# Attention values made with features in the rows, then turned to keys in the rows by quarters of the array

## The chip, the core and the metric

The kernel runs on one core of one Trainium2 chip. The metric is the device time of one execution in microseconds. The core has five engines that work side by side, each through its own instructions in their order, and that meet at semaphores: TensorE (PE in the profile; its weight loads are listed apart as PEld), VectorE (DVE), ScalarE (ACT), GpSimd (POOL) and SyncE (SP), which starts most transfers. PE writes its results to PSUM, eight banks of 512 fp32 columns on 128 partitions; the other engines read them from there and put them into SBUF, where PE's operands must lie.

## The reference

64 images of 3 x 96 x 96 are cut into 36 patches each; with a class token that makes 37 tokens of 256 features. Behind the token layer stand a transformer block (16 heads of 16 features, causal attention, a gated unit) and a mixture of 8 experts, each with a normalization ahead. Cut to the part that matters:

```python
q = (x @ wq).reshape(b, s, N_HEADS, HEAD_DIM)
k = (x @ wk).reshape(b, s, N_HEADS, HEAD_DIM)
v = (x @ wv).reshape(b, s, N_HEADS, HEAD_DIM)
...
probs = jax.nn.softmax(scores, axis=-1)
out = jnp.einsum('bhqk,bkhd->bqhd', probs, v).reshape(b, s, -1)
return out @ wo
```

The change is about `v`: for each image, a matrix with the 37 keys in the rows (partitions) and the 256 features in the columns.

## The kernel before

The images go through in four groups of 16 (592 tokens; `GT`), cut into five tiles of up to 128 tokens. A group has eight pairs of images (`PAIRS`). Two stages alternate. In the mix of group g (`mix_jobs`) the attention of its eight pairs runs, for each a score, two turns of the shares and two outputs (`out`), and beside it the gate of the expert layer for the group before. In the unit stage (`unit_jobs`) follow the merge of the heads (`wo`), the gated unit (`a2`, `glu`, `up`, `w2`), and, mingled in, the next group's patches and embeddings and its queries, keys (`a1`, `qk`, `qkT`) and values (`v`). Group 0's own are made in the head (`head_jobs`). After the last group come the rest of the gate and the experts.

Each entry of these lists is a job: PE fills one PSUM bank, another engine reads it. PE's order is the order of the lists, written by hand; ACT walks the same lists and takes up the kinds that are its own (`a1`, `qkT`, `v`, `glu`, `gate`, the shares), DVE and POOL have orders of their own. The class `Banks` hands the banks out in turn, six of them in the mix (0 to 3, 6 and 7; the scores have 4 and 5) and all eight elsewhere, so a job more in a list shifts the bank of every job behind it. Before it fills a bank, PE waits until the job that had it last has been read (`vacant_for`; the semaphore `bank_emptied` with the bank's number).

For the values, `a1T` holds the normalized tokens with features in the rows, `a1T[:, k, token]`, k = 0, 1. For each image PE takes 64 token columns (37 of the image and 27 of the next; `PITCH`) as the stationary operand and `wv_s[:, k, :]`, 256 columns, as the moving one. Two images share a pass, one in the upper 64 and one in the lower 64 columns of the array, so a tile is 128 rows by 64 columns. A group has four jobs of eight such fp32 matmuls, each job for two pairs, and ACT copies each bank of 512 columns to `V` (L1041). An fp32 matmul stands in the profile as two records of PE and of PEld, a transpose as one.

What follows the values: at the end of the unit stage come, in groups 1 and 2, one `slots` job (L895, small), then the four value jobs, then in the mix the turns `y` 0 to 2 of the gate's input (L714), the first score (mask L780, products L785), and the gate. The first score also needs POOL's masked keys (L1206), and these stand in POOL's queue behind the deviations of the last normalization, which DVE computes from `w2`'s last tile. In the attention, ACT takes the even heads of each pair's two outputs (L1059) and DVE adds the odd ones (L1427), which frees the two banks.

Of the kernel before, what the change touches and what calls it, by code (L numbers as in the profile page):

```python
# [14 lines left out]
P = 128  # L15
IMAGES, CH, SIDE, PATCH = 64, 3, 96, 16
GRID = SIDE // PATCH
# [113 lines left out]
def values(g):  # L131
    return [("v", g, i) for i in range(PAIRS // 2)]


def head_jobs():
    return (
        each_tile("embed", 0) + [("a1", 0, 0), ("a1", 0, 1), ("a1", 0, 2), ("qk", 0, 0), ("qk", 0, 1), ("qk", 0, 2), ("a1", 0, 3), ("a1", 0, 4)]
        + [("qkT", 0, 0), ("qk", 0, 3), ("qkT", 0, 1), ("qk", 0, 4), ("qkT", 0, 2), ("v", 0, 0), ("qkT", 0, 3), ("v", 0, 1), ("qkT", 0, 4),
           ("v", 0, 2), ("v", 0, 3)]
    )  # L140
# [61 lines left out]
def unit_jobs(g):  # L202
    fresh, late = g < LAST, 0 < g < LAST
    f = g + 1
    for t in range(NT):
        if late and t in (0, 2, 4):
            yield from channel(f, t // 2)
        if g == LAST and t == 2:
            yield ("out", g, 2 * PAIRS - 2)
            yield ("out", g, 2 * PAIRS - 1)  # L210
        yield ("wo", g, t)
    if g == LAST:
        yield ("logit", g - 1, NT - 1)
    if late:
        yield from (("embed", f, 0), ("embed", f, 1), ("embed", f, 2))
    elif fresh:
        yield ("embed", f, 3)
    yield from (("a2", g, 0), ("a2", g, 1), ("a2", g, 2))
    if late:
        yield ("embed", f, 3)  # L220
    if fresh:
        yield ("embed", f, 4)
    if g < LAST:
        yield from (("a2", g, 3), ("a2", g, 4))
    yield from unit_halves(g, 0)
    if g == LAST:
        yield from (("a2", g, 3), ("a2", g, 4))
    if g:
        yield ("pos", g - 1, 0)
    yield from unit_halves(g, 1)  # L230
    if fresh:
        yield from each_tile("a1", f)
        yield from (("qk", f, 0), ("qk", f, 1), ("qk", f, 2), ("w2", g, 0), ("qkT", f, 0), ("qk", f, 3), ("w2", g, 1), ("qkT", f, 1),
                    ("qk", f, 4), ("w2", g, 2), ("qkT", f, 2), ("qkT", f, 3), ("w2", g, 3), ("qkT", f, 4), ("w2", g, 4))
    else:
        yield from each_tile("w2", g)
    if g:
        yield ("slots", g - 1, 0)
    if f < GROUPS:
        yield from values(f)  # L240
# [69 lines left out]
def build(nc, x, tok_W, tok_b, cls_token, pos_enc, wq, wk, wv, wo, w1, w2, w3, ln1_g, ln1_b, ln2_g, ln2_b,  # L310
# [3 lines left out]
    with ctx:  # L314
# [45 lines left out]
        XC = PATCH * SIDE  # L360
        front = Area("front", 2 * XC + 2 * GRID * P + QK_RING * 2 * D + 2 * 2 * D + DM * (GT + PAST) + PK * D + NT * D + DM * 2 * D + DM * D)
        xin = front.cut(2 * XC).rearrange("p (b n) -> p b n", b=2)
        xp = front.cut(2 * GRID * P).rearrange("p (u w n) -> p u w n", u=2, w=GRID)
        qk = front.cut(QK_RING * 2 * D).rearrange("p (b n) -> p b n", b=QK_RING)
        swapped = front.cut(2 * 2 * D).rearrange("p (b n) -> p b n", b=2)
        a1T = front.cut(DM * (GT + PAST)).rearrange("p (k n) -> p k n", k=DM)
        WT = front.cut(PK * D).rearrange("p (k n) -> p k n", k=PK)
# [33 lines left out]
        yT = a2T  # L401
        hid_area = sb("hid", [P, FT * GT])
        hidT = hid_area[:].rearrange("p (f n) -> p f n", f=FT)
        gT = hidT[:, 0:GLU, :]
# [203 lines left out]
        def _(sp):  # L608
# [60 lines left out]

            full_of(sp, "v", LAST, PAIRS // 2 - 1)  # L670
            all_read(sp, "qkT", LAST, range(NT))
# [36 lines left out]
        def _(pe):  # L708
# [37 lines left out]
            def turn_queries(g, t):  # L746
# [5 lines left out]
                filled(mm, "qkT", g, t)  # L752

            def value(g, i):

                vacant_for(pe, "v", g, i)
                if i == 0:
                    all_read(pe, "a1", g, range(NT))
                if g == 0 and i == 0:
                    pe.wait_ge(setup_done, 1)  # L760
                to = bank("v", g, i)
                for p in range(2):
                    for k in range(DM):
                        for j in range(2):
                            a = (4 * i + 2 * p + j) * SEQ
                            mm = pe.matmul(to[PITCH * j:PITCH * (j + 1), p * D:(p + 1) * D], a1T[:, k, a:a + PITCH], wv_s[:, k, :],
                                           start=(k == 0), stop=(k == DM - 1), skip_group_check=True)
                filled(mm, "v", g, i)

# [29 lines left out]
            def attend(g, i):  # L799
                pair, j = i // 2, i % 2  # L800
                vacant_for(pe, "out", g, i)
                if i == 0:
                    all_read(pe, "v", g, range(PAIRS // 2))
                if j == 0:
# [93 lines left out]
            def do(kind, g, i):  # L898
# [14 lines left out]
                elif kind == "qkT":  # L913
                    turn_queries(g, i)
                elif kind == "v":
                    value(g, i)
                elif kind == "score":
# [90 lines left out]
        def _(act):  # L1008
# [30 lines left out]
            def value(g, i):  # L1039
                full_of(act, "v", g, i)  # L1040
                emptied(act.activation(V[:, 2 * i:2 * i + 2, :].rearrange("p a n -> p (a n)"), bank("v", g, i), ACT.Copy), "v", g, i)  # L1041

# [47 lines left out]
            def do(kind, g, i):  # L1090
# [8 lines left out]
                elif kind == "qkT":  # L1099
                    queries(g, i)  # L1100
                elif kind == "v":
                    value(g, i)
# [80 lines left out]
        def _(pool):  # L1183
# [52 lines left out]
            pool.memset(minus_half[:], -0.5)  # L1236
            pool.memset(a1T[:, :, GT:], 0.0)
            pool.memset(qT[:, :, GT:], 0.0)
# [555 lines left out]
```

## Time and profile before

| | us |
|---|---|
| median of 3 runs (649.0 to 649.86) | 649.39 |
| the profiled execution, its own time | 649.55 |
| its span, from the first to the last instruction | 647.6 |
| PE busy (PEld 423.4) | 574.6, 89% |
| DVE busy | 362.2, 56% |
| ACT busy | 226.8, 35% |
| POOL busy | 175.9, 27% |
| value matmuls (L766), 256 records | 29.0 |
| their copies by ACT (L1041), 16 | 9.6 |
| gate (L861), 256 records | 72.3 |
| gated unit's first half (L838), 352 records | 89.3 |

Matmuls overlap in the pipeline, so the mean of one record is longer than its share of the busy time: the busy time divided by the count tells the rate, the mean the time from start to end. A row of the timeline merges instructions of one line that follow each other: its start, its length, the engine, the line, the operands and the count. In brackets stands the idle time ahead of it and what ended it.

### The profile page before, as it was taken

The page shows a single profiled execution, that of the slowest core. Times are in us where ns is not written, and L with a number is a line of the kernel's source. Part 1 is how long each engine was busy: PE and PEld are TensorE (multiplying, and loading weights), DVE is VectorE, ACT ScalarE, POOL GpSimd, SP SyncE. Part 2 cuts the span into 40 slices and gives each one's busy share as a digit, 9 for nine tenths or more (in the row PEclk, how much of TensorE's full clock was granted, in tenths as well). Part 3 has the DMA queues.
Part 4 walks back from the last instruction along what each step waited for, and adds up shares of the span by engine and source line. Part 5 has one row for each costly group of instructions (what it writes and reads, how often), then busy time and mean ns, then how long its engine had stood idle before and what let it go on. Part 6 is the DMA issues. An engine that isn't in the chain of part 4 may idle for free. (4 is left out here: it accounts for less than half of the span.)

```text
span 647.6 us, 11534 instructions
## 1 busy us (share of the span) xinstructions
PE 574.6 (89%) x4405; PEld 423.4 (65%) x4405; DVE 362.2 (56%) x989; ACT 226.8 (35%) x537; POOL 175.9 (27%) x229
## 2 busy tenths in 40 slices
PE   2298979999999999999999999999999899896580
PEld 2274557776767788757667787767677678685230
DVE  1126377676457754794486565854776646434230
ACT  2101455423156532231474423322754221540130
POOL 5003455412246203123263131133452300100112
PEclk9577989999999999999999999999999999998686
DMA  9480120000000010030100100101910029403100
GB/s 242 102 274 1 37 74 3 2 1 1 21 19 2 2 37 1 9 105 1 39 1 3 37 1 2 39 1 39 348 44 1 3 62 365 169 2 126 61 3 6
DMA packets 23225, 36.94 MB, mean 57 GB/s; under 512 B 2598, under 2 KB 18696, under 8 KB 23167
## 3 DMA queue, kind: packets, MB, share of 16 engines
q1 hardware_dynamic: 20418, 34.19, 16.9%
q10 hardware_dynamic: 1774, 1.49, 0.7%
q0 software_dynamic: 976, 0.47, 0.5%
q8 instruction: 38, 0.62, 0.4%
q14 instruction: 19, 0.16, 0.1%
HBM read 30.99 MB, written 5.59 MB: 56 GB/s over the span
## 5 line engine op out<-in xcount | busy, mean ns | idle before, releaser
L838 PE MATMUL ps<-a2T,glu_area 128*128 128x296 f32 x352 | 89.3, 414 | 2.8 <-ACT a2T L1017 2.8
L838 PEld LDWEIGHTS ps<-a2T,glu_area 128*128 128x128 f32 x352 | 66.3, 190 | 23.0 <-issue 3.0
L861 PE MATMUL ps<-a2T,gate_area 128*128 128x296 f32 x256 | 72.3, 422 | 1.9 <-ACT a2T L1014 1.9
L871 PE MATMUL ps<-gate_area,hid 128*128 128x256 f32 (+1 forms) x320 | 73.1, 383 | 0.0
L1214 POOL TENSOR_TENSOR mix<-mix,share 128x592 f32<-128x592 f32 x32 | 40.1, 1254 | 106.9 <-DVE share L1420 106.9
L871 PEld LDWEIGHTS ps<-gate_area,hid 128*128 128x128 f32 (+1 forms) x320 | 57.1, 182 | 11.5
L1190 POOL TENSOR_SCALAR var_eps<-mv 128x3 f32<-128x3 f32 (+1 forms) x32 | 7.6, 238 | 207.0 <-DVE mv L1338 207.0
L733 PE MATMUL ps<-front,hid 128*128 128x256 f32 (+1 forms) x240 | 56.0, 390 | 0.8 <-issue 0.7
L861 PEld LDWEIGHTS ps<-a2T,gate_area 128*128 128x128 f32 x256 | 45.6, 190 | 16.7 <-issue 5.4
L850 PE MATMUL ps<-glu_area,hid 128*128 128x256 f32 (+1 forms) x240 | 54.4, 379 | 0.0
L733 PEld LDWEIGHTS ps<-front,hid 128*128 128x128 f32 (+1 forms) x240 | 44.1, 187 | 11.1 <-issue 2.5
L850 PEld LDWEIGHTS ps<-glu_area,hid 128*128 128x128 f32 (+1 forms) x240 | 43.2, 182 | 11.6 <-issue 4.5
L1050 ACT ACTIVATE mix<-ps 128x512 f32<-128x512 f32 x64 | 34.8, 599 | 40.7 <-PE ps L796 40.5
L1206 POOL TENSOR_TENSOR mix<-mix,con 128x296 f32<-128x296 f32 x64 | 45.7, 735 | 0.0
L1479 DVE SCALAR_TENSOR_TENSOR hid<-act_area 128x296 f32<-128x296 f32 x64 | 34.9, 545 | 14.6 <-ACT act_area L1087 14.6
L1086 ACT ACTIVATE act_area<-ps,gate_exp_bias 128x296 f32<-128x296 f32 x64 | 32.4, 507 | 27.7 <-PE ps L861 26.3
L743 PE MATMUL ps<-front 128*128 128x512 f32 (+1 forms) x80 | 39.0, 628 | 1.1 <-ACT front L1017 1.0
L1198 POOL TENSOR_TENSOR front<-front 128x512 f32<-128x512 f32 (+1 forms) x20 | 26.1, 1305 | 50.7 <-DVE front L1399 50.7
L1410 DVE TENSOR_REDUCE top<-ps 128x16 f32<-128x592 f32 x32 | 24.3, 761 | 22.9 <-PE ps L785 22.9
L1418 DVE TENSOR_REDUCE total<-mix 128x16 f32<-128x592 f32 x32 | 24.6, 770 | 21.3 <-ACT mix L1045 20.9
L1072 ACT ACTIVATE act_area<-ps 128x296 f32<-128x296 f32 x40 | 16.7, 418 | 56.0 <-PE ps L838 56.0
L722 PE MATMUL ps<-con,front 96*128 96x96 f32 x144 | 17.2, 278 | 20.3 <-DVE front L1359 19.9
(183 smaller groups left out, 932.2 us busy)
## 6 DMA issues: line engine op xcount, KB each, us to landing
front<-in_x SPq DMA_DIRECT2D x11, 576.0 KB, 5.6
front<-in_L_ffn_exp_wi SPq DMA_DIRECT2D x3, 1024.0 KB, 11.0
front<-in_L_ffn_exp_wo SPq DMA_DIRECT2D x3, 1024.0 KB, 12.6
mix<-in_L_ffn_exp_wi SPq DMA_DIRECT2D x3, 1024.0 KB, 10.0
mix<-in_L_ffn_exp_wo SPq DMA_DIRECT2D x3, 1024.0 KB, 12.4
glu_area<-in_L_attn_w SPq DMA_DIRECT2D x3, 640.0 KB, 7.2
token_rows<-y SPq DMA_DIRECT2D x3, 528.0 KB, 3.1
gate_area<-in_L_ffn_gate_wi SPq DMA_DIRECT2D x1, 1024.0 KB, 9.6
```

Of the source, the lines that this page charges most:

```text
L733: mm = pe.matmul(bank("embed", g, t)[0:n, 0:D], patT[:, k, a:a + n], WT[:, k, :], start=(k == 0), stop=(k == PK - 1))
L743: mm = pe.matmul(bank("qk", g, t)[0:n, :], a1T[:, k, a:a + n], wqk_s[:, k, :], start=(k == 0), stop=(k == DM - 1))
L838: mm = pe.matmul(bank(kind, g, i)[:, 0:HALF], w[:, k, :], a2T[:, k, n * HALF:(n + 1) * HALF], start=(k == 0), stop=(k == DM - 1))
L850: mm = pe.matmul(bank("w2", g, t)[0:n, 0:D], gT[:, f, a:a + n], w2_s[:, f, :], start=(f == 0), stop=(f == GLU - 1))
L861: mm = pe.matmul(bank("gate", g, i)[:, 0:HALF], gwi_s[:, k, f * P:(f + 1) * P], yT[:, k, n * HALF:(n + 1) * HALF], start=(k == 0), stop=(k ...
L871: mm = pe.matmul(bank("logit", g, t)[0:n, 0:D], hidT[:, f, a:a + n], gwo_s[:, f, :], start=(f == 0), stop=(f == FT - 1))
L1050: emptied(act.activation(probsT[:, p % 2, r, :], bank("turn", g, 2 * p + r), ACT.Copy), "turn", g, 2 * p + r)
L1086: act.activation(ex[:, i % 3, :], bank("gate", g, i)[:, 0:HALF], ACT.Exp, bias=gate_exp_bias[:, f:f + 1])
L1198: pool.tensor_tensor(qk[0:n, t % QK_RING, :], qk[0:n, t % QK_RING, :], swapped[0:n, t % 2, :], ALU.add).then_inc(qk_ready, 1)
L1206: last = pool.tensor_tensor(kx[:, i % 2, m, :, :], kT[:, m:m + 1, i * 2 * SEQ:(i + 1) * 2 * SEQ].to_broadcast([P, 4, 2 * SEQ]), con[:, C_H ...
L1214: pool.tensor_tensor(probs[:, s % 3, :, 0:SEQ], probs[:, s % 3, :, 0:SEQ], share[:, s % 2, :].rearrange("p (h a) -> p h a", a=1).to_broadc ...
L1479: dve.scalar_tensor_tensor(hidT[:, f, n * HALF:(n + 1) * HALF], ex[:, i % 3, :], LA, lin[:, i % 3, :], ALU.subtract, ALU.min).then_inc(hid ...
```

## The change

`wv_s` becomes the stationary operand. A new job `vT` (four a group) makes values with features in the rows: for feature half m and token half h, two matmuls with 128x128 weights and 296 dense token columns; ACT copies each result to `vT`, in the last two of the eight blocks of `hid`, which are free at that time. Then PE turns them to keys in the rows: `vT` is taken by quarters, 64 features by 64 token columns, as the stationary operand, with a 64x64 piece of the identity as the moving one. Two feature halves (r, the row half) and two images (j, the column half) make the four quarters of the array. Such a quarter's results go to bank r, so that PE's `value` fills two banks at once, with 32 matmuls, for four pairs; it is called twice a group. ACT's four copies of 512 columns stay, with another order of columns.

The lists change with it: `vT` stands among the query turns in the head, and in the unit stage two `vT` jobs come ahead of the last `w2` job and two behind it. `a1T` loses its padding, `hid` gains it. SP waits for the last `vT` in place of the last value before it loads the first expert weights.

```diff
 def values(g):
-    return [("v", g, i) for i in range(PAIRS // 2)]
+    return [("v", g, i) for i in range(4)]
...
-        + [("qkT", 0, 0), ("qk", 0, 3), ("qkT", 0, 1), ("qk", 0, 4), ("qkT", 0, 2), ("v", 0, 0), ("qkT", 0, 3), ("v", 0, 1), ("qkT", 0, 4),
-           ("v", 0, 2), ("v", 0, 3)]
+        + [("qkT", 0, 0), ("qk", 0, 3), ("vT", 0, 0), ("qkT", 0, 1), ("qk", 0, 4), ("vT", 0, 1), ("qkT", 0, 2), ("vT", 0, 2), ("qkT", 0, 3),
+           ("vT", 0, 3), ("qkT", 0, 4)] + values(0)
...
-                    ("qk", f, 4), ("w2", g, 2), ("qkT", f, 2), ("qkT", f, 3), ("w2", g, 3), ("qkT", f, 4), ("w2", g, 4))
+                    ("qk", f, 4), ("w2", g, 2), ("qkT", f, 2), ("qkT", f, 3), ("w2", g, 3), ("qkT", f, 4), ("vT", f, 0), ("vT", f, 1),
+                    ("w2", g, 4), ("vT", f, 2), ("vT", f, 3))
...
-            full_of(sp, "v", LAST, PAIRS // 2 - 1)
+            full_of(sp, "vT", LAST, 3)
...
+                for k in range(DM):
+                    mm = pe.matmul(bank("vT", g, i)[:, 0:HALF], wv_s[:, k, m * P:(m + 1) * P], a1T[:, k, h * HALF:(h + 1) * HALF], start=(k == 0), stop=(k == DM - 1))
+                filled(mm, "vT", g, i)
+
+            def value(g, i):
+
+                for r in range(2):
+                    vacant_for(pe, "v", g, 2 * i + r)
+                if i == 0:
+                    all_read(pe, "vT", g, range(4))
+                for p in range(4):
+                    for m in range(DM):
                         for j in range(2):
-                            a = (4 * i + 2 * p + j) * SEQ
-                            mm = pe.matmul(to[PITCH * j:PITCH * (j + 1), p * D:(p + 1) * D], a1T[:, k, a:a + PITCH], wv_s[:, k, :],
-                                           start=(k == 0), stop=(k == DM - 1), skip_group_check=True)
-                filled(mm, "v", g, i)
+                            a = m * GT + (2 * (4 * i + p) + j) * SEQ
+                            for r in range(2):
+                                own = slice(64 * r, 64 * r + 64)
+                                mm = pe.matmul(bank("v", g, 2 * i + r)[PITCH * j:PITCH * (j + 1), (2 * p + m) * 64:(2 * p + m + 1) * 64], vT[own, a:a + PITCH], ident[own, own],
+                                               start=True, stop=True, skip_group_check=True)
...
+            def feature_values(g, i):
+                full_of(act, "vT", g, i)
+                emptied(act.activation(vT[:, i * HALF:(i + 1) * HALF], bank("vT", g, i)[:, 0:HALF], ACT.Copy), "vT", g, i)
```

On PE, at the end of group 0's unit stage, before (L850 is the last `w2` job, L766 the values, L714 the turns of `y`; in brackets the semaphores waited for):

```order
L850 MATMUL ps<-glu_area,hid 80x256 [waits bank_emptied7]
L850 MATMUL ps<-glu_area,hid 80x256 x5
L766 MATMUL ps<-front 64x256 [waits bank_emptied6,bank_emptied7,bank_emptied5,bank_emptied0,bank_emptied4]
L766 MATMUL ps<-front 64x256 x7
...
L766 MATMUL ps<-front 64x256 [waits bank_emptied3]
L766 MATMUL ps<-front 64x256 x7
L714 MATMUL ps<-con,y 128x128 [waits y_ready,bank_emptied0]
...
L714 MATMUL ps<-con,y 128x128 [waits y_ready,bank_emptied1]
```

and after (L765 is `vT`, L865 the last `w2` job, L780 the turn by quarters, L717 the turns of `y`):

```order
L765 MATMUL ps<-front 128x296 [waits bank_emptied4]
...
L865 MATMUL ps<-glu_area,hid 80x256 [waits bank_emptied5]
...
L765 MATMUL ps<-front 128x296 [waits bank_emptied7]
L765 MATMUL ps<-front 128x296
L780 MATMUL ps<-con,hid 64x64 [waits bank_emptied4,bank_emptied6,bank_emptied3,bank_emptied7,bank_emptied1,bank_emptied0]
L780 MATMUL ps<-con,hid 64x64 x31
L780 MATMUL ps<-con,hid 64x64 [waits bank_emptied3,bank_emptied2]
L780 MATMUL ps<-con,hid 64x64 x31
L717 MATMUL ps<-con,y 128x128 [waits y_ready,bank_emptied2]
...
L717 MATMUL ps<-con,y 128x128 [waits y_ready,bank_emptied3]
```

The turns of `y` had banks 0 and 1, which the first two of the four value jobs had filled; they now have banks 2 and 3, which the second half of the turn fills just ahead.

On PE, at the turn from group 0's attention to its merge, before (L812 is an output of the attention, L828 a merge):

```order
L812 MATMUL ps<-mix 32x74 [waits bank_emptied3,bank_emptied2,bank_emptied0]
L812 MATMUL ps<-mix 32x74 x7
L812 MATMUL ps<-mix 32x74 [waits bank_emptied1]
L812 MATMUL ps<-mix 32x74 x7
L828 MATMUL ps<-wo_s,attnT 128x256 [waits bank_emptied6,bank_emptied7,unit_weights_in,bank_emptied2]
```

and after (L827 and L843 are the same two):

```order
L827 MATMUL ps<-mix 32x74 [waits bank_emptied1,bank_emptied0,bank_emptied6]
L827 MATMUL ps<-mix 32x74 x7
L827 MATMUL ps<-mix 32x74 [waits bank_emptied7]
L827 MATMUL ps<-mix 32x74 x7
L843 MATMUL ps<-wo_s,attnT 128x256 [waits bank_emptied2,bank_emptied3,unit_weights_in,bank_emptied6]
```

The last two outputs stood in banks 0 and 1 and the first merge in bank 2; now the outputs stand in banks 6 and 7 and the merge in bank 6, which the output two jobs ahead has just filled.

On PE, at the turn from group 2's attention to the next group's patches, before (L722 is a patch turn):

```order
L812 MATMUL ps<-mix 32x74 [waits bank_emptied2,bank_emptied1]
L812 MATMUL ps<-mix 32x74 x7
L812 MATMUL ps<-mix 32x74 [waits bank_emptied3]
L812 MATMUL ps<-mix 32x74 x7
L722 MATMUL ps<-con,front 128x96 [waits bank_emptied6,xp_ready]
```

and after (L725):

```order
L827 MATMUL ps<-mix 32x74 [waits bank_emptied2,bank_emptied1]
L827 MATMUL ps<-mix 32x74 x7
L827 MATMUL ps<-mix 32x74 [waits bank_emptied3]
L827 MATMUL ps<-mix 32x74 x7
L725 MATMUL ps<-con,front 128x96 [waits bank_emptied2,xp_ready]
```

The first two patch turns had banks 6 and 7 and now have banks 2 and 3, those of the last two outputs. In group 1 it is the third and fourth patch turn (banks 6 and 7) that have the banks of the last two outputs.

## Rows read from the trace of the kernel before

**Rows 1.** windows: length, busy us of PE, PEld, DVE, ACT, POOL; clock, DMA

```profile
172.80:183.30 10.50, 10.50 (x86) 7.00 (x85) 4.26 (x11) 2.92 (x7) 3.62 (x6) 1.00 0.18 59
...
183.30:307.30 124.00, 121.94 (x938) 92.60 (x936) 82.14 (x223) 50.41 (x123) 36.10 (x45) 1.00 0.08 21
```

**Rows 2.** timeline, end of group 0: start, length, engine, line, operands, count

```profile
172.80 2.76 PE L850 MATMUL ps<-glu_area,hid 128*80 128x256 f32 x12
...
175.49 7.15 PE L766 MATMUL ps<-front 128*64 128x256 f32 x64
...
182.57 0.88 PE L714 MATMUL ps<-con,y 128*128 128x128 f32 x6
...
183.28 0.41 PE L780 MATMUL ps<-mask_bf,ident_bf 128*128 128x296 bf16 x2
```

**Rows 3.** timeline, end of group 1, with slots between

```profile
307.34 2.76 PE L850 MATMUL ps<-glu_area,hid 128*80 128x256 f32 x12
...
309.94 0.37 PE L895 MATMUL ps<-digits,attnT 128*128 128x4 bf16 x9
...
318.30 0.41 PE L780 MATMUL ps<-mask_bf,ident_bf 128*128 128x296 bf16 x2
```

**Rows 4.** timeline, end of the head: value jobs to first score

```profile
70.01 1.95 PE L766 MATMUL ps<-front 128*64 128x256 f32 x16
...
71.89 0.66 PE L751 MATMUL ps<-con,front 128*128 128x128 f32 x4
...
74.36 0.50 PE L751 MATMUL ps<-con,front 80*128 80x80 f32 x4
...
74.79 3.69 PE L766 MATMUL ps<-front 128*64 128x256 f32 x32
...
78.41 0.42 PE L780 MATMUL ps<-mask_bf,ident_bf 128*128 128x296 bf16 x2
```

**Rows 5.** groups by line and shape: count | busy us, mean ns

```profile
L838 PE MATMUL ps<-a2T,glu_area 128*128 128x296 f32 x352 | 89.3, 414 | 2.8 <-ACT a2T L1017 2.8
...
L1072 ACT ACTIVATE act_area<-ps 128x296 f32<-128x296 f32 x40 | 16.7, 418 | 56.0 <-PE ps L838 56.0
```

**Rows 6.** timeline: two ACT copies of whole banks in a row

```profile
115.13 1.09 ACT L1050 ACTIVATE mix<-ps 128x512 f32<-128x512 f32 x2
```

**Rows 7.** groups by line and shape: the small tiles of TensorE

```profile
L785 PE MATMUL ps<-mix 64*64 64x148 f32 x512 | 24.2, 304 | 0.0
...
L812 PE MATMUL ps<-mix 37*32 37x74 f32 x1024 | 16.5, 229 | 0.4 <-ACT mix L1050 0.4
```

**Rows 8.** timeline: one score job; full-array matmuls of few columns

```profile
78.76 0.74 PE L785 MATMUL ps<-mix 64*64 64x148 f32 x16
...
271.42 1.04 PE L880 MATMUL ps<-sel,ones 128*128 128x32 f32 x8
...
272.32 0.40 PE L881 MATMUL ps<-selcum,ones 128*128 128x40 f32 x2
```

**Rows 9.** timeline, POOL: masked keys of two pairs, group 0's end

```profile
178.30 2.70 POOL L1206 TENSOR_TENSOR mix<-mix,con 128x296 f32<-128x296 f32 x4
```

**Rows 10.** timeline, from attention to the merge, group 0

```profile
116.81 4.58 PE L828 MATMUL ps<-wo_s,attnT 128*128 128x256 f32 x20
...
117.46 0.50 DVE L1427 SCALAR_TENSOR_TENSOR attnT<-ps,con,mix 128x74 f32<-128x74 f32 x2 [0.39 <-ACT mix L1059]
```

**Rows 11.** timeline, from attention to the patches, group 1

```profile
238.26 1.21 PE L722 MATMUL ps<-con,front 96*128 96x96 f32 x12
...
239.25 0.47 DVE L1427 SCALAR_TENSOR_TENSOR attnT<-ps,con,mix 128x74 f32<-128x74 f32 x2
...
239.31 1.92 PE L828 MATMUL ps<-wo_s,attnT 128*128 128x256 f32 x8
```

**Rows 12.** timeline, from attention to the patches, group 2

```profile
373.25 1.21 PE L722 MATMUL ps<-con,front 96*128 96x96 f32 x12
...
374.24 0.47 DVE L1427 SCALAR_TENSOR_TENSOR attnT<-ps,con,mix 128x74 f32<-128x74 f32 x2
```

More of the change, by code:

```diff
@@ L360, in build @@
         XC = PATCH * SIDE
-        front = Area("front", 2 * XC + 2 * GRID * P + QK_RING * 2 * D + 2 * 2 * D + DM * (GT + PAST) + PK * D + NT * D + DM * 2 * D + DM * D)
+        front = Area("front", 2 * XC + 2 * GRID * P + QK_RING * 2 * D + 2 * 2 * D + DM * GT + PK * D + NT * D + DM * 2 * D + DM * D)
         xin = front.cut(2 * XC).rearrange("p (b n) -> p b n", b=2)
@@ L365, in build @@
         swapped = front.cut(2 * 2 * D).rearrange("p (b n) -> p b n", b=2)
-        a1T = front.cut(DM * (GT + PAST)).rearrange("p (k n) -> p k n", k=DM)
+        a1T = front.cut(DM * GT).rearrange("p (k n) -> p k n", k=DM)
         WT = front.cut(PK * D).rearrange("p (k n) -> p k n", k=PK)
@@ L401, in build @@
         yT = a2T
-        hid_area = sb("hid", [P, FT * GT])
-        hidT = hid_area[:].rearrange("p (f n) -> p f n", f=FT)
+        hid_area = sb("hid", [P, FT * GT + PAST])
+        hidT = hid_area[:, 0:FT * GT].rearrange("p (f n) -> p f n", f=FT)
+        vT = hid_area[:, GLU * GT:]
         gT = hidT[:, 0:GLU, :]
@@ L752, in turn_queries @@
                 filled(mm, "qkT", g, t)
-            def value(g, i):
-                vacant_for(pe, "v", g, i)
+            def feature_values(g, i):
+                m, h = i // 2, i % 2
+                vacant_for(pe, "vT", g, i)
                 if i == 0:
                     all_read(pe, "a1", g, range(NT))
[L759 to L763, printed above, removed]
-                        for j in range(2):
-                            a = (4 * i + 2 * p + j) * SEQ
-                            mm = pe.matmul(to[PITCH * j:PITCH * (j + 1), p * D:(p + 1) * D], a1T[:, k, a:a + PITCH], wv_s[:, k, :],
-                                           start=(k == 0), stop=(k == DM - 1), skip_group_check=True)
-                filled(mm, "v", g, i)
+                    if g == 0:
+                        pe.wait_ge(setup_done, 1)
+                for k in range(DM):
[8 more added lines that the diff above has]
+                    for m in range(DM):
+                        for j in range(2):
+                            a = m * GT + (2 * (4 * i + p) + j) * SEQ
[3 more added lines that the diff above has]
+                                               start=True, stop=True, skip_group_check=True)
+                                if (p, m, j) == (3, DM - 1, 1):
+                                    filled(mm, "v", g, 2 * i + r)
             def score(g, i):
@@ L802, in attend @@
                 if i == 0:
-                    all_read(pe, "v", g, range(PAIRS // 2))
+                    all_read(pe, "v", g, range(4))
                 if j == 0:
@@ L914, in do @@
                     turn_queries(g, i)
-                elif kind == "v":
-                    value(g, i)
+                elif kind == "vT":
+                    feature_values(g, i)
+                elif kind == "v" and i % 2 == 0:
+                    value(g, i // 2)
                 elif kind == "score":
@@ L1040, in value, with feature_values @@
                 full_of(act, "v", g, i)
-                emptied(act.activation(V[:, 2 * i:2 * i + 2, :].rearrange("p a n -> p (a n)"), bank("v", g, i), ACT.Copy), "v", g, i)
+                own = V[:, 4 * (i // 2):4 * (i // 2) + 4, :].rearrange("p a (m r c) -> p a m r c", m=DM, r=2)[:, :, :, i % 2, :]
+                emptied(act.activation(own, bank("v", g, i).rearrange("p (a m c) -> p a m c", a=4, m=DM), ACT.Copy), "v", g, i)
+            def feature_values(g, i):
+                full_of(act, "vT", g, i)
+                emptied(act.activation(vT[:, i * HALF:(i + 1) * HALF], bank("vT", g, i)[:, 0:HALF], ACT.Copy), "vT", g, i)
             def powers(g, s):
@@ L1100, in do @@
                     queries(g, i)
+                elif kind == "vT":
+                    feature_values(g, i)
                 elif kind == "v":
@@ L1236, in _ @@
             pool.memset(minus_half[:], -0.5)
-            pool.memset(a1T[:, :, GT:], 0.0)
+            pool.memset(hid_area[:, FT * GT:], 0.0)
             pool.memset(qT[:, :, GT:], 0.0)
```

## The prediction

> **What bounds the kernel now.** I read the windows by stage first. From group 0's last sums to the first score of group 1, TensorE (PE) is busy for the whole 10.50 us, and in the 124.00 us of group 1 behind it for 121.94 us, with the clock granted at 1.00, its 2.4 GHz level [rows 1]. ACT has 2.92 us of work in the 10.50. So PE sets the time in these stages, and what PE saves or waits there reaches the end almost whole. Next I read the timeline around the value jobs. In group 0 the last w2 job (L850) starts at 172.80, the values (L766) at 175.49, the y turns at 182.57 and the first score (L780) at 183.28: 10.48 us from the w2 job to the score [rows 2]. With the slots job between, in groups 1 and 2, the same way takes 318.30 - 307.34 = 10.96 [rows 3]; group 2 repeats it within 0.01.
>
> **The values themselves.** Today's values cost PE 182.57 - 175.49 = 7.08 us a group [rows 2], and in the head 1.88 us for the first job (70.01 to 71.89), the same for the second, which ends at 74.36, and 3.62 for the last two (74.79 to 78.41), 7.4 in all [rows 4]. Each fp32 matmul shows as two records. The change puts two things in their place. The feature-row values, vT, are 8 matmuls a group of L838's shape, 16 records; L838 takes 89.3/352 = 0.254 us a record [rows 5]: 4.06 us. The turn to key rows is 64 matmuls, 128 records, of 64x64 quarters with 64 moving columns, a shape that the trace does not have. The nearest rows bound it. The score's 64x64 quarters move 148 columns; 16 records last 0.74 us and one 0.30, so they start (0.74 - 0.30)/15 = 0.029 us apart [rows 7, 8], which 64/148 of the columns makes 0.0125. The attention outputs (L812, 74 columns) cost 16.5/1024 = 0.016 a record [rows 7]. Weights bound it too: with 32 columns and fewer moving, L880's eight records start (272.32 - 271.42)/8 = 0.112 apart whatever they move [rows 8], the load of 128 weight columns; 64 columns would be 0.056, and a quarter of that with four quarters at work is 0.014. I take 0.014, 1.8 us a group; the ends are 0.0125 and 0.029, 1.6 and 3.7 us. So PE's own work falls from 7.08 to 4.06 + 1.8 = 5.9 us: 1.2 a group, 4.8 in all, if nothing waits.
>
> **A rule that speaks against it.** The Trainium skill (TensorE: Matmul & The Clock Gate, The mechanism) says that weight loads overlap matmuls in flight only where the row group differs. By it the two quarters on the same rows would load in turn, and the time would be that of the second rival. The score's four quarters, two to a row half, do start 0.029 apart, a quarter of 148 columns' double pass, so the trace does not show this turn-taking at 148 columns; at 64 no run here shows it.
>
> **The new waits at the end of a group.** PE now waits twice for ACT's copies. First, the turn cannot start before ACT has copied the last vT out: 0.414 - 0.254 = 0.16 us for the matmul's tail, 0.42 for a 296-column copy as L1072's [rows 5], some 0.1 of hand-overs, 0.7 in all. Second, the order of the changed program shows that the first two y turns now go into the banks of the third and fourth value copies, two jobs back, where before they were four jobs back. Two ACT copies of 512 columns take 1.09, so they start 0.49 apart and one lasts 0.60 [rows 6]. From the w2 job's old start in group 0: vT 4.06 and w2 2.69 make 6.75; the copy, 7.45; the first half of the turn, 0.9, and 0.2 of tail, 8.55; the fourth copy starts 3 x 0.49 later and ends at 10.6; the last two y turns, two thirds of the old 0.71 [rows 2], put the score at 11.15. Before it was 10.48: **+0.7**. In groups 1 and 2 the slots job (309.94 - 307.34 = 2.60 behind the w2 start [rows 3]) stands inside the wait for the copy, so 2.60 takes the place of 2.69: some 11.06 against 10.96, **+0.1** each. The copies thus eat the whole saving there.
>
> What is moved past: w2's last job starts two vT jobs, 2.0 us, later, and with it the sum, the statistics and POOL's masked keys. Those of the first pair were done half through 178.30 to 181.00, at 179.65 [rows 9]; 2.0 later they are still 2 us ahead of the score. ACT's four vT copies, 1.7 us, stand in its queue where nobody else waits. SP's wait before the expert weights moves from the last value to the last vT, so these loads start some 3 us earlier; I cost that at nothing, since their tiles are dead by then and nobody waits for them there, and bound it at 0.1 either way. The smaller `front` and the memset on `hid` cost nothing that I can find.
>
> **The head.** There the vT jobs stand between the query turns, and the last query turn (74.36 to 74.79, 0.43 us [rows 4]) lies between the last vT and the turn. So 7.4 goes, and 4.06, 1.8, 0.1 for the first weights and 0.25 of uncovered copy come: **-1.2**. No y follows, and DVE, ACT and POOL all idle towards the first score, so the score comes that much earlier.
>
> **Banks elsewhere.** The four added jobs a group turn the ring of PSUM banks. At three places a job falls on the bank of an attention output that was filled two to four jobs before, and must wait for DVE's combination of the last pair (L1427). In group 0 the first merge starts at 116.81; DVE's first half is done at 117.46 + 0.25, so it would start at 117.76: **+0.95** [rows 10]. DVE's sums follow the merge, so that chain moves too. In group 1 the third patch turn would start two jobs behind 238.26, at 238.79; the output is free at 239.25 + 0.24 and 0.05 of hand-over: **+0.75** [rows 11]. In group 2 the first patch turn starts at 373.25; its bank comes free at 374.24 + 0.24 + 0.05: **+1.3** [rows 12].
>
> **The sum.** -1.2 + 0.95 + 0.7 + 0.75 + 0.1 + 1.3 + 0.1 = +2.7 us. The profiled execution took 649.55 (its span of 647.6 and 1.95 around it), so 652.25; it stood 0.16 above the median of the runs, 649.39, so I predict **652.1**.
>
> **Rivals.** *Lost time is absorbed.* PE has 124.00 - 121.94 = 2.06 us of idle left in a group [rows 1]. If the waits at the three bank turns only move into it, their 3.0 us vanish and the rest is -0.3: 649.1. For it: part of that idle waits for DVE's and POOL's normalizations. Against: those chains begin with PE's merges, which are late by the same time.
>
> *Weights load in turn.* If two quarters on the same rows take turns, a record costs 0.112/4 = 0.028, near the score's 0.029, and the turn 3.6 us: the head loses 1.8 of its gain. In the three later groups the last two copies start when the second half is filled, so the score comes 1.65 later: 3 x 1.65 + 1.8 = 6.8 more, 658.9. Against: L812's 0.016 a record with four quarters on one row half.
>
> *The copies do not hold PE* (the other side, faster). If ACT empties the value banks before PE asks, all of PE's saved work counts: 4 x 1.2 = 4.8, 644.6 (649.39 - 4.8) if the bank turns are free as well. It decides from the point at which four copies, 0.49 apart, fit into the second half of the turn, 0.9 us; 1.5 does not fit.
>
> **How the numbers follow.** Forecast 0.62 (650.3 to 654), absorbed 0.20, weights in turn 0.13, faster 0.05. The range of 648.9 to 654.5 takes in the first two and leaves out the others. A measurement of this kernel can tell about 0.2%, 1.3 us, from no change. Slower by more: 0.58 of the forecast's 0.62 and the 0.13, 0.71; within: 0.04 + 0.20 = 0.24; faster: 0.05.
>
> **What would show it.** In the profile after: vT near 0.254 a record; 64 turn records of one half in about 0.9 us (1.8 for weights in turn); PE idle before the y turns, ended by ACT's value copies, about 0.8 us in each of three groups; idle of 0.95, 0.75 and 1.3 before the first merge, a patch of group 2 and a patch of group 3, ended by the same combination of the odd heads; the first score of group 0 at about 77.2. I am wrong if PE stands still at none of these, or if the turn's records are 0.03 apart.

## The result and the profile after

The changed kernel takes 654.47 us (median of five runs beside the kernel before), against 649.39: a ratio of 1.0072, 95% interval 1.0047 to 1.0098. It is slower. Its profiled execution took 653.32 us with a span of 651.4; that of before took 649.55 with 647.6. So the two traces account for +3.8 us; the medians are 5.1 apart, and the interval of the ratio, which is +3.1 to +6.4 us, holds both. The forecast was +2.7.

The waits of TensorE (PE) in the changed kernel: what was waited for, us in all, how often, the longest. In the new line numbers L780 is the turn, L717 the y turns, L843 the merge, L725 the patch turns, L800 the score.

```profile
PE ps L717 <- ACT mix L1059: 2.2, 3, 0.7
PE ps L725 <- DVE attnT L1451: 2.0, 2, 1.3
...
PE ps L800 <- issue: 1.3, 1, 1.3
PE ps L843 <- DVE attnT L1451: 0.9, 1, 0.9
PE ps L780 <- ACT hid L1063: 0.9, 2, 0.6
```

All five are new, and four of them are waits that the prediction named. A sixth new line of the list, L754 <- POOL front, 1.4 us, is left out: it stands ahead of the changed jobs, and the run with the bank ring alone (below), whose head is that of the kernel before, has it too, with 2.3. The timeline shows where they stand, and the first scores of the groups (L795) show what they do to the end.

```profile
74.60 2.10 PE L780 MATMUL ps<-con,hid 64*64 64x64 f32 x128 [0.32 <-ACT hid L1063]
76.62 0.42 PE L795 MATMUL ps<-mask_bf,ident_bf 128*128 128x296 bf16 x2
76.98 0.73 PE L800 MATMUL ps<-mix 64*64 64x148 f32 x15
79.01 0.34 PE L800 MATMUL ps<-mix 64*64 64x148 f32 x1 [1.30 <-issue]
...
81.03 0.42 PE L795 MATMUL ps<-mask_bf,ident_bf 128*128 128x296 bf16 x2 [0.54 <-DVE mix L1436]
...
117.55 4.58 PE L843 MATMUL ps<-wo_s,attnT 128*128 128x256 f32 x20 [0.92 <-DVE attnT L1451]
...
180.90 2.10 PE L780 MATMUL ps<-con,hid 64*64 64x64 f32 x128 [0.60 <-ACT hid L1063]
182.10 2.07 ACT L1059 ACTIVATE mix<-ps 128x512 f32<-128x512 f32 x4 [1.35 <-PE ps L780]
183.73 1.15 PE L717 MATMUL ps<-con,y 128*128 128x128 f32 x6 [0.74 <-ACT mix L1059]
184.82 0.41 PE L795 MATMUL ps<-mask_bf,ident_bf 128*128 128x296 bf16 x2
...
241.17 0.69 PE L725 MATMUL ps<-con,front 96*128 96x96 f32 x6 [0.69 <-DVE attnT L1451]
...
320.90 0.41 PE L795 MATMUL ps<-mask_bf,ident_bf 128*128 128x296 bf16 x2
...
377.25 1.18 PE L725 MATMUL ps<-con,front 96*128 96x96 f32 x12 [1.33 <-DVE attnT L1451]
...
457.48 0.41 PE L795 MATMUL ps<-mask_bf,ident_bf 128*128 128x296 bf16 x2
```

Two rows of the kernel before that were not among those shown, the second score of group 0 and the first of group 3:

```profile
81.21 0.42 PE L780 MATMUL ps<-mask_bf,ident_bf 128*128 128x296 bf16 x2 [0.57 <-DVE mix L1412]
...
453.61 0.41 PE L780 MATMUL ps<-mask_bf,ident_bf 128*128 128x296 bf16 x2
```

With [rows 2, 3, 4] this gives the account, after minus before at each of these scores:

| start of | before | after | difference | gained since the line above |
|---|---|---|---|---|
| score 0, group 0 | 78.41 | 76.62 | -1.79 | |
| score 1, group 0 | 81.21 | 81.03 | -0.18 | +1.61 |
| score 0, group 1 | 183.28 | 184.82 | +1.54 | +1.72 |
| score 0, group 2 | 318.30 | 320.90 | +2.60 | +1.06 |
| score 0, group 3 | 453.61 | 457.48 | +3.87 | +1.27 |

From there the difference stays. The changed kernel's second profiled execution (the next section) gives +0.68 at the second score of group 0 (81.89) and then +1.73, +1.06 and +1.27 (185.69, 321.77, 458.35): the steps from group to group repeat within 0.01, while the head differs by 0.86 between two executions of one program.

What the values and the turn cost by themselves, from the groups by line (busy us, mean ns of one record):

```profile
L765 PE MATMUL ps<-front 128*128 128x296 f32 x64 | 17.7, 414 | 0.0
...
L780 PE MATMUL ps<-con,hid 64*64 64x64 f32 x512 | 8.4, 219 | 1.2 <-ACT hid L1063 0.9
```

That is 4.4 and 2.1 us a group. The first figure counts tails under which the next job already runs: from start to start, in group 1, the values take 2.04 and 1.99 us (309.65 to 311.69 and 314.28 to 316.27), 4.03 in all, and the turn in the head 2.02 (74.60 to 76.62).

### The profile page after: what moved, and what is told of

Read it like the earlier page. It is cut to its first block and busy times, and to the rows that moved or that the text cites. A ratio compares the mean times of both kernels' runs of the same rounds, so it can differ in the third digit from the quotient of the medians.

```text
span 651.4 us, 12207 instructions
## 1 busy us (share of the span) xinstructions
PE 571.2 (88%) x4725; PEld 426.0 (65%) x4725; DVE 362.6 (56%) x989; ACT 233.2 (36%) x553; POOL 176.3 (27%) x229
## 5 line engine op out<-in xcount | busy, mean ns | idle before, releaser
L865 PE MATMUL ps<-glu_area,hid 128*128 128x256 f32 (+1 forms) x240 | 54.4, 379 | 0.0
L865 PEld LDWEIGHTS ps<-glu_area,hid 128*128 128x128 f32 (+1 forms) x240 | 43.4, 182 | 12.0 <-issue 4.4
L746 PE MATMUL ps<-front 128*128 128x512 f32 (+1 forms) x80 | 37.3, 606 | 0.8 <-ACT front L1034 0.7
L725 PE MATMUL ps<-con,front 96*128 96x96 f32 x144 | 17.8, 281 | 21.4 <-DVE front L1383 17.9
L811 PE MATMUL ps<-con,mix 128*128 128x128 f32 x256 | 34.5, 279 | 0.0
```

Source lines behind the costliest of these rows:

```text
L746: mm = pe.matmul(bank("qk", g, t)[0:n, :], a1T[:, k, a:a + n], wqk_s[:, k, :], start=(k == 0), stop=(k == DM - 1))
L811: mm = pe.transpose(bank("turn", g, i)[:, j * P:(j + 1) * P], src, ident)
L865: mm = pe.matmul(bank("w2", g, t)[0:n, 0:D], gT[:, f, a:a + n], w2_s[:, f, :], start=(f == 0), stop=(f == GLU - 1))
```

## The experiments

Each kernel was timed beside the kernel before on the same chip, unless a single time is named. Before had a median of 650.63 us beside the first four (to the load of pixels), of 650.68 beside the moved merges, the 64 small matmuls and the two kernels with y first, and of 650.30 beside the last.

**The changed kernel again.**

> The changed kernel as it is, once more, as the yardstick for the runs beside it. If the profiled execution told all of it, it stands 3.8 us above the kernel before (653.3 against 649.6 in the two profiled executions); if the median did, 5.1 us. In its trace the TensorE stall of 1.30 us inside the first score burst of group 0, put down to 'issue', should be there again if it belongs to the program, and be gone or elsewhere if it was an accident of one execution.

Measured: 654.70, ratio 1.0069 (1.0044 to 1.0093). The stall in the first score burst is there again, 1.35 us long; it belongs to the program. The profiled execution took 653.76, 0.9 below the median.

```profile
79.88 0.34 PE L800 MATMUL ps<-mix 64*64 64x148 f32 x1 [1.35 <-issue]
...
81.89 0.43 PE L795 MATMUL ps<-mask_bf,ident_bf 128*128 128x296 bf16 x2 [0.54 <-DVE mix L1436]
```

**The bank ring alone.** The kernel before, values as before, with

```diff
             self.jobs[(kind, g, i)] = (bank, self.uses[bank])
             self.uses[bank] += 1
+            if kind == "v" and i == 3:
+                self.turn += 4
```

> The kernel before, with its values made as before; only the counter that deals out the PSUM banks is advanced by four behind the last value job of each group, as the four added jobs of the change advance it. So wo(0,0), patch(2,2) and patch(3,0) meet the same freshly filled banks as in the changed kernel, while no turn, no extra copy and no wait of y for a value copy is there. Theory (three bank waits cost what they show in the trace of the changed kernel, 0.92, 0.69 and 1.33 us, and each reaches the end): 2.9 us slower than before, about 652.3. Rival (a wait there is absorbed by TensorE's later idle time): within 0.5 us of before. What the turn itself adds or saves is then the difference to the changed kernel.

Measured: 654.49, ratio 1.0057 (1.0037 to 1.0076), +3.7 us (2.4 to 4.9), about as slow as the changed kernel itself. The wait list has the two patch waits, and the timeline has the merge:

```profile
PE ps L724 <- DVE attnT L1429: 2.0, 2, 1.3
...
PE ps L830 <- DVE attnT L1429: 0.9, 1, 0.9
```

```profile
116.65 0.52 PE L814 MATMUL ps<-mix 37*32 37x74 f32 x32 [0.39 <-ACT mix L1052]
118.09 6.27 PE L830 MATMUL ps<-wo_s,attnT 128*128 128x256 f32 x20 [0.92 <-DVE attnT L1429]
```

The rival that lets the waits be absorbed falls: it allowed 0.5 us. The theory's 2.9 us lie inside the interval. In the trace the ways from group 0's second score to group 1's first, and from there to the first scores of groups 2 and 3, are 2.67, 0.91 and 1.22 us longer than before, against waits of 0.92, 0.69 and 1.33: each wait reaches the next group nearly whole, and a surplus of some 1.7 us stands in the first way. Its place is the second row. The merge's 20 records take 6.27 us here, against 4.58 before [rows 10] and after. The windows show what goes with it (length, busy us and counts of PE, PEld, DVE, ACT and POOL, PE's granted clock, DMA share, GB/s):

```profile
116.00:117.50 1.50, 0.78 (x63) 0.46 (x43) 0.50 (x2) 0.99 (x4) 0.00 (x0) 1.00 0.06 11
117.50:119.00 1.50, 0.91 (x2) 0.75 (x3) 0.49 (x2) 0.21 (x1) 0.00 (x0) 0.74 0.00 0
119.00:120.50 1.50, 1.50 (x5) 1.22 (x4) 0.39 (x1) 0.00 (x0) 0.00 (x0) 0.50 0.00 0
```

PE stood idle for 1.3 of the 2.1 us from 116.0 to 118.1, and then the granted clock stood at 0.50, the 1.2 GHz level, while the first part of the merge ran.

**The changed kernel with its banks turned.** The counter is advanced at the start of each section, so that no job meets a bank still being copied out:

```diff
+            self.turn += (1, 0, 1, 4)[g]
             self.section(mix_jobs(g), MIX_BANKS)
+            self.turn += (3, 4, 6, 0)[g]
             self.section(unit_jobs(g), ALL_BANKS)
```

> The changed kernel with the bank counter advanced by a few at the start of each section, so that wo(0,0), the y turns and the patches no longer land on a bank whose last filling is being copied out; all work is the same. Theory: the waits of 0.92, 0.69, 1.33 and three times 0.74 us go, 5.2 us in all, so some 5 us faster than the changed kernel, 648 to 649.5, at or just below the kernel before. Rival (it is the turn and its copies that cost, and another wait ends the idle time instead): no more than 1 us faster than the changed kernel.

Measured: 649.57, ratio 0.9978 (0.9963 to 0.9993): 5.1 us below the changed kernel and slightly below the kernel before. The waits of L717, L725 and L843 are gone. One of them came back in part: the y copies stand on ScalarE (ACT) behind the four value copies, and the first gate job waits for them.

```profile
182.48 0.87 PE L719 MATMUL ps<-con,y 128*128 128x128 f32 x6
...
184.81 3.23 PE L878 MATMUL ps<-a2T,gate_area 128*128 128x296 f32 x12 [0.53 <-ACT a2T L1033]
```

So the edit to the arithmetic was a small gain, and the loss came with the numbering of its jobs.

**The load of pixels moved.** SyncE waits for the first score before it issues the third load for group 1:

```diff
+            full_of(sp, "score", 0, 0)
             load_next(1, 2)
             load_next(2, 0)
```

> The changed kernel; only the third 0.58 MB load of pixels for group 1 is issued after the first score burst of group 0 (SyncE waits for that bank to be filled) rather than at 72.5 us. In the trace of the changed kernel TensorE's 16 KB instruction fetch started at 76.52 us, as the last packets of that load left, and the stall of 1.30 us ended at 79.01. Theory (the fetch stood behind the load): the fetch starts earlier, at about 75, the stall goes, group 0's later scores start 1.3 us earlier and the end comes 1 to 1.3 us earlier. Rival (the turn simply uses up instructions faster than any fetch brings them): the stall stays and the time is that of the changed kernel within 0.4 us.

Measured: 655.59, ratio 1.0061 (1.0038 to 1.0084), no gain that can be told. In the trace the stall shrinks, but does not go:

```profile
75.58 2.10 PE L781 MATMUL ps<-con,hid 64*64 64x64 f32 x128 [0.32 <-ACT hid L1064]
...
79.20 0.34 PE L801 MATMUL ps<-mix 64*64 64x148 f32 x1 [0.50 <-issue]
...
81.21 0.42 PE L796 MATMUL ps<-mask_bf,ident_bf 128*128 128x296 bf16 x2 [0.54 <-DVE mix L1437]
```

From the start of the turn to the second score it is 5.63 us, against 6.43 after. The 16 KB packet on the instruction queue (q8) starts at 76.60 here, 1.02 us behind the turn's start, and in the changed kernel at 76.52, 1.92 us behind it, where the load's packets run until then. The transfers of the changed kernel from 70 to 84 us, in 40 slices of 0.35, show the load up to the 19th and the next instruction packet alone in the 31st; the row of the queue from 76.5 to 77.5 has the first one (7.1% of 16 engines' 1.0 us, 1.14 us on one engine):

```profile
DMA  0000000000297589833000000000001000000000
GB/s 0 0 0 0 0 0 0 0 0 0 53 228 158 158 351 404 211 88 82 0 0 0 0 0 0 0 0 0 0 0 47 0 0 0 23 0 0 0 0 0
...
q8 instruction: 1, 0.02, 7.1%
```

Both theories hold a part: the fetch stood behind the load for 0.9 us, and without the load it is still too slow for the turn. Why the median did not follow isn't shown: in this one execution the merge at 117.73 took 6.17 us, which would cover the gain, but how many of the seven had such a merge is not on record.

**Only the merges moved.** The counter jumps ahead of wo(0,0) and by the rest of 24 behind wo(0,4):

```diff
+                if (kind, g, i) == ("wo", 0, 0):
+                    self.turn += 6
+                if (kind, g, i) == ("embed", 1, 3):
+                    self.turn += 18
                 bank = ring[self.turn % len(ring)]
```

> The changed kernel with only the five wo jobs of group 0 moved on to other PSUM banks (the bank counter jumps by 6 ahead of them and by 18 behind them, so that every later job has the bank it had); y and the patches still wait. In two traced executions the changed kernel's wait of 0.92 us ahead of wo(0,0) was followed by wo at the granted clock 1.0 (4.58 us for its 20 matmuls), in the executions of two experiments by a fall to 0.5 for 3.41 us (6.17 and 6.27 us). Theory (the wait is what lets the clock fall there, in a part of the executions): the wait goes, no fall at that place, and the median comes down by more than the 0.92 us itself, by 1 to 2.6 us. Rival (the fall has nothing to do with the wait): the median comes down by 0.9 us or less, and falls of the clock at about 118 us are to be found here too.

Measured: 653.57, ratio 1.0041 (1.0025 to 1.0057), 1.1 us below the changed kernel's 654.70. That is the wait and little more, and the intervals overlap, so the times don't decide. The traces of all runs do better. The 0.92 us wait ahead of wo(0,0) stands in six of them: the merge takes 4.58 us in three and 6.14, 6.17 and 6.27 in the other three. It is absent in six, the kernel before included, and there the merge takes 4.56 to 4.58 in every one; here:

```profile
117.46 4.58 PE L847 MATMUL ps<-wo_s,attnT 128*128 128x256 f32 x20
```

This points to the wait as what makes a fall of the clock at this place possible, in half of the executions seen, at 1.6 to 1.7 us. It is indicated and not shown: were the wait without influence, three falls among twelve executions would still all meet the six with the wait in 1 case of 11 (20 of 220). Such falls are not tied to it alone: in this run and in the last one of this section one stands in group 3, behind PE's wait of 1.95 us for a2T, which is in the other runs without it.

**The instruction stream shifted.** Small matmuls ahead of the first work, while PE waits for weights:

```diff
+            for _ in range(64):
+                pe.matmul(bank("wt", 0, 0)[0:32, 0:8], ident[0:32, 0:32], ident[0:32, 0:8], start=True, stop=True, skip_group_check=True)
             pe.wait_ge(tokw_in, 16)
```

> The changed kernel with 64 small 32x32 matmuls more (128 instructions with their weight loads) on TensorE while it waits for the token weights at the start; their output is overwritten. It moves every later instruction by half of a 16 KB fetch (256 instructions of 64 bytes). Theory (the stall of 1.30 to 1.35 us in the first score burst is the wait for the next 16 KB of instructions, which the dense turn used up): the stall moves by about 64 matmuls of the stream, so out of the first score burst to an earlier place, into the turn itself, or shrinks below 0.5 us. Rival (the stall belongs to the place: score, its operand or the load): it stays inside the first score burst, 15 matmuls behind its start, at 1.3 us.

Measured: one time, 655.54. The stall stayed behind the 15th record:

```profile
78.28 0.73 PE L800 MATMUL ps<-mix 64*64 64x148 f32 x15
80.03 0.28 PE L800 MATMUL ps<-mix 64*64 64x148 f32 x1 [1.02 <-issue]
```

It decides nothing, by a mistake of mine: an fp32 matmul is two weight loads and two matmul records, so 64 of them are 256 instructions, a whole 16 KB, and the shift brings every boundary back to its place. With 32:

> The changed kernel with 32 small matmuls ahead on TensorE. In the run with 64 the trace shows 128 weight loads and 128 matmul records for them, 256 instructions in all, which is a whole 16 KB fetch and not half of one, so the stall had to stay where it was whatever causes it. 32 make 128 instructions. In the changed kernel the stall comes after the turn's 128 matmul records, two of the mask and 15 of the first score. Theory (the end of a 16 KB piece of instructions, reached too fast after the turn began): the stall leaves the first score burst; the end of the piece now lies some 64 matmul records earlier, near record 80 of the 128 of the turn, so the gap is to be seen there, or is gone if that piece was fetched in time. Rival (it belongs to the score burst): 1.0 to 1.35 us idle behind the 15th matmul of the first score again.

Measured: one time, 653.72 (before beside it 649.22). The stall has left the score, which now runs through, and the second score comes 4.83 us after the turn's start, held only by VectorE (DVE):

```profile
76.03 2.09 PE L780 MATMUL ps<-con,hid 64*64 64x64 f32 x128 [0.32 <-ACT hid L1065]
78.05 0.43 PE L795 MATMUL ps<-mask_bf,ident_bf 128*128 128x296 bf16 x2
78.41 0.74 PE L800 MATMUL ps<-mix 64*64 64x148 f32 x16
...
80.86 0.42 PE L795 MATMUL ps<-mask_bf,ident_bf 128*128 128x296 bf16 x2 [0.57 <-DVE mix L1438]
```

A 16 KB packet had come in at 65.81, ten microseconds ahead. So the stall belongs to the place in the instruction stream, not to the score. From the first to the second score it is 2.81 us here, against 2.80 before [rows 4] and 4.41 in the changed kernel: the stall costs 1.6 us there. The time did not come down with it: in this execution the first score starts at 78.05, later than in both profiled executions of the changed kernel (76.62 and 77.43).

**y ahead of the turn.** Banks turned (other numbers, since the order changed), and the y turns and copies ahead of the value turn and its copies:

```diff
+            self.turn += (3, 0, 0, 5)[g]
             self.section(mix_jobs(g), MIX_BANKS)
+            self.turn += (4, 6, 3, 2)[g]
...
-    if f < GROUPS:
-        yield from values(f)
...
         yield from (("y", g - 1, 0), ("y", g - 1, 1), ("y", g - 1, 2))
+        yield from values(g)
...
                         do("y", g - 1, t)
+                    for job in values(g):
+                        do(*job)
```

> The changed kernel with its bank counter advanced so that no job lands on a bank still being copied out (as the earlier run with turned banks), and besides with the three y turns ahead of the value turn on TensorE, and ScalarE's y copies ahead of the value copies. In the run with turned banks TensorE still waited 0.60 us for the last copy of the features in group 0 (0.1 in the others) and 0.53 us for a y copy that stood behind four value copies (in each of three groups). Theory (these two waits are on the path): y's 0.9 us lies under the 0.60, the gate no longer waits, and the time is 1 to 2 us below the run with turned banks, 647.5 to 648.5, clearly below the kernel before. Rival (the next wait, that of score for its keys, takes their place): no more than 0.4 us below the run with turned banks.

Measured: 647.91, ratio 0.9959 (0.9942 to 0.9975), 2.8 us below before and 1.7 below the turned banks alone; that second step fits the theory, but the two intervals overlap. The second score of group 0, and behind it the end of the group, which runs through:

```profile
82.11 0.43 PE L796 MATMUL ps<-mask_bf,ident_bf 128*128 128x296 bf16 x2 [0.54 <-DVE mix L1439]
...
180.24 0.82 PE L718 MATMUL ps<-con,y 128*128 128x128 f32 x6
181.00 2.10 PE L781 MATMUL ps<-con,hid 64*64 64x64 f32 x128
183.14 0.41 PE L796 MATMUL ps<-mask_bf,ident_bf 128*128 128x296 bf16 x2
...
184.15 3.26 PE L877 MATMUL ps<-a2T,gate_area 128*128 128x296 f32 x12
...
317.43 0.48 PE L801 MATMUL ps<-mix 64*64 64x148 f32 x7
318.43 0.59 PE L801 MATMUL ps<-mix 64*64 64x148 f32 x9 [0.52 <-issue]
```

The last two rows are a second stall of the same kind, in the first score of group 2; there, too, a 16 KB packet on q8 had just come (316.04 to 316.99). It came with the order of this run: the kernel before and the changed kernel run through at this place, and so does the last run of this section, which has this order and a shifted stream. And the profiled pair is not 2.8 us apart for the edit alone: at the second score of the last group this kernel is 1.1 us ahead, and the other 1.7 come behind it, where from the last score to the end (492.08 before, 490.98 here) it takes 153.85 us and the kernel before 155.56. The run with the bank ring alone, which is the kernel before in that stretch, took 153.85 there as well.

**And the load later.** The same with SyncE's wait for the first score:

> The same, and besides the third load of pixels for group 1 behind the first score burst. Moving that load alone shortened the stall in the first score burst from 1.35 to 0.50 us, while the median of the whole did not come down. Theory (the head of group 0 has slack behind its second score, since TensorE waits there for pixel copies): the same time as without the later load, within 0.5 us. Rival (the 0.85 us reach the end): 0.85 us faster.

Measured: 646.97, ratio 0.9946 (0.9925 to 0.9966), the fastest here. The stall is 0.32 us. The trace is 0.50 us ahead of the other at the second score of group 0 (81.61 and 82.11), another half microsecond ahead behind the first score of group 2, where the other's stall of 0.52 stood, and keeps most of it to the end (its span is 644.0, the other's 644.8). The median is 0.94 lower, which fits the rival; the two intervals overlap, so this step is indicated and not shown.

```profile
79.60 0.34 PE L802 MATMUL ps<-mix 64*64 64x148 f32 x1 [0.32 <-issue]
```

**y first, with the 32 small matmuls.**

> The run with the y turns first (banks turned, y ahead of the value turn), with the 32 small matmuls ahead that took the fetch stall out of the first score burst; the load of pixels is where the change has it. Theory (the 1.1 us of the stall reach the end as far as the second score's next wait, for VectorE's share of the first score, allows, which began 0.6 us after TensorE was done in the run with 32 alone): about 0.6 us below the run with y first alone (647.9), so 647.3, like the run with the later load (647.0), and below the kernel before. Rival (pixel copies set the later scores of group 0): the time of the run with y first alone, within 0.3 us.

Measured: 647.46, ratio 0.9947 (0.9924 to 0.9970), twelve runs from 644.88 to 652.79. That is 0.45 below y first alone, between the theory's 0.6 and the rival's 0.3, and the intervals overlap: the times don't decide. The profiled one is the slowest of them, and shows the stall where the shift put it, behind record 83 of the turn:

```profile
76.38 1.46 PE L781 MATMUL ps<-con,hid 64*64 64x64 f32 x83 [0.32 <-ACT hid L1066]
80.72 0.92 PE L781 MATMUL ps<-con,hid 64*64 64x64 f32 x45 [2.87 <-issue]
```

The instruction packet that came at 65.81 in the run before with 32 started at 78.17 here, at the end of the load of pixels. Why one execution asks for it early and another late stays open; no run here tells it.

## Why the prediction was right, and where its size was off

**Right: direction and places.** All three bank terms came as worked out from the nearest rows: +0.95 and 0.92 measured, +0.75 and 0.69, +1.3 and 1.33. The y turns wait 0.74 us (0.8 was named), the turn 0.60 for its last copy in group 0 (0.7 less hand-overs). The stretch from group 0's second score to group 1's first lost 1.72, where 0.95 and 0.7 had been put. Groups 1 and 2 lost 1.06 and 1.27, where 0.85 and 1.4 had been put.

**Right: the rivals' fall.** *Weights load in turn* asked for 3.6 us a group; the turn takes 2.10. There the Trainium skill (TensorE: Matmul & The Clock Gate, The mechanism) says that a weight load overlaps a running matmul only where the row group differs. The trace doesn't agree at this shape, if a load of 64 columns costs the 0.056 us that the prediction estimated from L880: 128 records, two quarters to a row group, in 2.10 us. Whether the loads overlapped or were cheaper than that, no run tells. *Lost time is absorbed* fell with the ring alone. *The copies do not hold PE* was wrong for the change as it is; with y first it comes true. From group 0's second score to the first of group 1 that kernel takes 183.14 - 82.11 = 101.03, against 183.28 - 81.21 = 102.07, so 1.04 saved, close to the 1.2 forecast. From the second score of group 1 to the first of group 2 it saves 1.03 as well, and in the third such way 0.73; 0.85 of that is lost again in the stall of group 2.

**Wrong: the head.** The step "so the score comes that much earlier", -1.2, took the score's start for the end of the way. The start did come, at 76.62 (77.2 forecast); the second score was only 0.18 earlier, and 0.68 later in the second profiled execution. The missing term is the stall of 1.30 us inside the first score: PE had run out of instructions. I had counted the turn's 128 records by their time and not as 256 instructions, a whole 16 KB piece gone in 2.1 us, while the packet that brings a piece took 1.14 us and PE went on some 1.35 us after its end (76.52 + 1.14 = 77.66; PE resumed at 79.01). In all nine traces that show the stall PE resumes 1.2 to 1.6 us behind the packet's end. That this is the cause is shown by the two shifts: by half a piece the stall leaves the score and, where the packet is late, appears half a piece earlier. The three groups came to 1.72 + 1.06 + 1.27 = 4.05, where the forecast had 3.9; so of the +3.87 that the first pair of traces shows at the last line of the table, the miss against +2.7 is almost all in the head, -0.18 in place of -1.2.

**Luck in the number.** 654.47 lies 0.03 us below the upper end of the stated range, 654.5, and the second timing of the same kernel, 654.70, lies above it. The direction and the three group terms were worked out; that the time fell inside the range was luck.

**Open: the last microsecond.** The medians are 1.3 further apart than the profiled pair. Chance could do that: the pair's 3.8 lies inside the interval, and the profiled execution of the changed kernel was the fastest of its five. One cause is indicated besides. The merge behind the new wait takes 1.6 to 1.7 us more when the granted clock falls; neither profiled execution of the changed kernel shows this fall, three of the six executions with the wait do. Half of 1.65 would be 0.8 of the 1.3, an estimate from six traces. The prediction had no such term: it costed a wait at its own length only.

## What to carry to other kernels

Where buffers are dealt out by a running counter, an edit that changes the number of jobs renumbers every buffer behind it: list which jobs then meet a buffer filled a few jobs before, and turn the counter back, before judging the edit itself. Here the renumbering cost 3.7 us alone (2.4 to 4.9), and with it undone and the order on ACT mended the edit saved 1.0, 1.0 and 0.7 us on the ways between the groups, less what the instruction stalls took back. Where a long burst of small instructions is added, count the instructions as bytes to be fetched, not only as time, and look which load is in flight at that moment.

## What the runs showed of the hardware that was not expected

- A burst of 256 PE instructions in 2.1 us can outrun the instruction fetch. The stall reads as "issue" in the waits. In the first score of group 0 it lasted 1.02 to 1.35 us where the 16 KB packet started at the end of a 0.58 MB load, and 0.32 and 0.50 where that load was moved; it lasted 2.87 where a shift of the stream put it inside the turn, with the packet at the end of the load, at 78.17.
- An idle stretch of 0.92 us may cost more than itself: behind it PE's granted clock fell to 0.50 in three of six executions, and 20 matmul records took 6.14 to 6.27 us in place of 4.58; in six executions without the wait it did not fall there. Twelve executions indicate this and don't show it.
- 64x64 quarters with 64 moving columns, each with its own weight load, run at 128 records in 2.10 us, 16 ns a record with the tail.
